# Ten sample units instead of eight, with small units at both ends, and y stored as one row

**Profile.** The page is one execution under the profiler, slowest core; times in us unless marked ns, Lnnn a source line. Parts: engine busy times, 40 slices in busy tenths (PEclk is TensorE's granted clock), DMA queues, the critical chain, the costliest instruction groups (busy, mean ns, idle before and its releaser), DMA issues.

```text
span 356.2 us, 4141 instructions
## 1 busy us (share of the span) xinstructions
PE 303.8 (85%) x1638; PEld 134.7 (38%) x1638; DVE 287.5 (81%) x148; ACT 88.8 (25%) x167; POOL 235.4 (66%) x236
## 2 busy tenths in 40 slices
PE   0019759599999998999999998999899989999990
PEld 0019423143324334343334355433343554432370
DVE  1000589599999999999999998999999989978900
ACT  1001011440109002801080119110810172015020
POOL 4757747798774977897779776977892029405700
PEclk9999989989999999999999999999999999999997
DMA  6506996977980997099609974789279656000000
GB/s 208 138 6 214 401 419 168 387 285 288 422 345 1 318 430 304 6 362 421 266 5 353 382 148 171 260 289 409 99 280 429 92 241 236 2 2 0 0 2 0
DMA packets 21413, 78.25 MB, mean 220 GB/s; under 512 B 10545, under 2 KB 15409, under 8 KB 17170
## 3 DMA queue, kind: packets, MB, share of 16 engines
q1 hardware_dynamic: 10322, 75.35, 57.1%
q0 software_dynamic: 4096, 1.06, 2.3%
q10 hardware_dynamic: 6976, 1.58, 2.2%
HBM read 76.39 MB, written 1.57 MB: 219 GB/s over the span
## 4 chain that ended last, share of the span: by engine, by line
PE 46%; DVE 17%; POOL 12%; issue 11%; DMA 7%; ACT 4%; SPq 1%; ACTq 0%; DVEq 0%; POOLq 0%
PE acc L617 36%; POOL gath L303 8%; DVE ring L548 7%; DVE ring L534 5%; DMA x0sh_own<-x_scratch 4%; PE x_ps L617 3%; DVE x0sh_own L563 3%; POOL x0sh_own L333 3%; PE aux L736 2%; DVE x0sh_shared L563 2%; ACT x_sb L373 2%; DMA x_scratch<-x_t 1%; PE aux L636 1%; POOL relu_z L311 1%; ACT x_ps L373 1%
## 5 line engine op out<-in xcount | busy, mean ns | idle before, releaser
L617 PE MATMUL acc<-ring,w_sb 128*64 128x512 f32 x640 | 146.3, 604 | 12.8 <-DVE ring L534 7.8
L303 POOL DMA_INDIRECT gath<-table,rows_sb x128 | 121.2, 947 | 43.4 <-issue 34.6
L548 DVE TENSOR_TENSOR ring<-x0sh_own,x_ps 128x2048 f32<-128x2048 f32 x48 | 106.1, 2278 | 0.0
L333 POOL TENSOR_TENSOR x0sh_own<-x0sh_own,x_sb 128x1024 f32<-128x1024 f32 x34 | 79.7, 2377 | 38.4 <-ACT x_sb L373 38.4
L617 PEld LDWEIGHTS acc<-ring,w_sb 128*64 128x64 f32 x640 | 53.3, 139 | 96.4 <-issue 74.2
L617 PE MATMUL acc<-x0sh_own,w_sb 128*64 128x512 f32 x336 | 75.0, 594 | 0.0
L563 DVE TENSOR_TENSOR x0sh_own<-x0sh_own,x_ps 128x2048 f32<-128x2048 f32 (+1 forms) x30 | 65.5, 2243 | 0.0
L534 DVE TENSOR_TENSOR ring<-x0sh_own,aux 128x2048 f32<-128x2048 f32 x16 | 35.9, 2279 | 34.8 <-DMA x0sh_own<-x_scratch 31.0
L373 ACT ACTIVATE x_ps<-acc 64x512 f32<-64x512 f32 x62 | 35.3, 570 | 85.7 <-PE acc L617 63.1
L617 PEld LDWEIGHTS acc<-x0sh_own,w_sb 128*64 128x64 f32 x336 | 23.7, 137 | 44.4 <-issue 42.3
L548 DVE TENSOR_TENSOR ring<-x0sh_shared,x_ps 128x2048 f32<-128x2048 f32 x16 | 35.8, 2278 | 0.0
(11 more groups left out here) (51 smaller groups left out, 122.2 us busy)
## 6 DMA issues: line engine op xcount, KB each, us to landing
x0sh_own<-x_scratch SPq DMA_DIRECT2D x23, 2048.0 KB, 14.3
x0sh_shared<-x_scratch SPq DMA_DIRECT2D x8, 2048.0 KB, 7.7
x0rep<-x_scratch SPq DMA_DIRECT2D x8, 512.0 KB, 7.4
gath<-table,rows_sb POOLq DMA_INDIRECT x128, 6.3
x0sh_own<-x_scratch SPq DMA_DIRECT2D x2, 1024.0 KB, 8.9
w_sb<-w SPq DMA_DIRECT2D x2, 512.0 KB, 6.5
x_scratch<-x_t ACTq DMA_DIRECT2D x8, 128.0 KB, 2.0
x0far<-x_scratch SPq DMA_DIRECT2D x8, 128.0 KB, 7.4
```

The source lines that it names most:

```text
L303: pool.indirect_dma_start(out=gath[p % 2][:, D * jj:D * jj + D], out_offset=None, in_=table, in_offset=bass.IndirectOffsetOnAxis(ap=rows_s ...
L333: nc.gpsimd.tensor_tensor(chunk, chunk, x2_sb[:], ALU.mult).then_inc(p2_pool, 1)
L548: nc.vector.tensor_tensor(ring[:, turn % RING, :, :], x0_chunks(q, GC * g, GC), x1_bc, ALU.mult).then_inc(ring_ready, 1)
L617: last = nc.tensor.matmul(to[64 * t:64 * t + 64, :], w, prod[:, TILE * t:TILE * t + TILE], start=start, stop=stop)
```

**Old kernel.**

| | before |
|---|---|
| time, median of 3 | 358.99 us |
| profiled execution's own time | 358.82 us |
| its span | 356.2 us |
| TensorE matmul (PE) busy | 303.8 us (85%) |
| VectorE (DVE) busy | 287.5 us (81%) |
| GpSimd (POOL) busy | 235.4 us (66%) |
| ScalarE (ACT) busy | 88.8 us (25%) |
| mean granted TensorE clock | 0.983 |
| shifted slots, DRAM to SBUF, 2048 KB | 14.3 us from issue to landing (median) |
| x0 to the scratch, 128 KB | 2.0 us from issue to landing (median) |

**Computes.**

```python
e = jnp.stack([tbl_0[ids[:, 0]], tbl_1[ids[:, 1]], ...], axis=1)   # (512, 32, 16)
x0 = xk = e
outs = []
for W in (W0, W1, W2):                     # (32, 32, 64), (32, 64, 64), (32, 64, 64)
    xk = relu(einsum('bmd,bhd,mhk->bkd', x0, xk, W))
    outs.append(sum(xk, axis=2))
h = concatenate([*outs, dense_ctx], axis=1)            # (512, 208)
h = maximum(h @ W_top1 + b_top1, 0.0)                  # (512, 512)
h = maximum(h @ W_top2 + b_top2, 0.0)                  # (512, 256)
y = h @ W_top3                                         # (512, 1)
```

**Patch.** The 512 samples are cut into ten units: 32, 32, six of 64, 32, 32 samples. The small units use the same buffers and ring slots with half the columns (a unit's width is 512 or 1024), and eight gathers instead of sixteen. The z sums of the first two and last two small units together make the last MLP block. Unit 1 is gathered right behind unit 0 and transposed ahead of layer 0 of unit 0, and the unused matmuls between go from 48 to 32. The two first chunks of every unit are loaded by a DMA of their own. All of unit 0's layer-2 chunks are multiplied by VectorE. GpSimd's gathers are dealt out anew (2, 4, then 3 at each of four points of a unit). y is computed as one row of 128 in one partition, and stored as 512 contiguous bytes, where it was one column over 128 partitions. The longer pieces of the diff that only rename or pass the width are left out.

```diff
-BS = PAIR // D
+UNITS = (32, 32, 64, 64, 64, 64, 64, 64, 32, 32)
+FIRST_FULL = 2
...
-        y_sb = sb("y_sb", [P, NB])
+        y_sb = sb("y_sb", [1, NB * P])
...
-        x0_ps = aux[:, TILE + 2 * P:PAIR]
-        y_ps = aux[:, TILE:TILE + 1]
+        y_ps = aux[0:1, TILE:TILE + P]
...
-        def x0_chunks(q, c, n):
-
+        def x0_ps(u):
+
+            return aux[:, TILE + 2 * P:TILE + 2 * P + FJS[u] * D]
+
+        def x0_chunks(u, c, n):
+
+            w = width(u)
             if c < NC - LC:
-                return x0sh_own[q][:, c:c + n, :]
-            return x0sh_shared[:, c - (NC - LC):c - (NC - LC) + n, :]
+                return x0sh_own[u % 2][:, c * w:(c + n) * w].rearrange("p (c w) -> p c w", w=w)
+            c -= NC - LC
+            return x0sh_shared[:, c * w:(c + n) * w].rearrange("p (c w) -> p c w", w=w)
+
+        def ring_slot(u, turn):
+
+            return ring[:, turn % RING, :, 0:width(u)]
...
         def pool_chunks(p):
 
-            return (2, 3, 8, 9, 11) if p >= NP - 2 else (2, 3, 8, 9)
+            if p == 0:
+                return ()
+            return (2, 3, 8, 9, 11) if p >= NU - 3 else (2, 3, 8, 9)
 
         def dve_chunks(p):
 
-            if p == NP - 1:
+            if p == NU - 1:
                 return ((12, 1), (13, 1), (14, 2), (0, 2), (4, 2), (6, 2), (10, 1))
-            return ((14, 2), (0, 2), (4, 2), (6, 2), (10, 1 if p == NP - 2 else 2))
+            if p == 0:
+                return tuple((c, GC) for c in (14, *range(0, NC - LC, GC)))
+            return ((14, 2), (0, 2), (4, 2), (6, 2), (10, 1 if p >= NU - 3 else 2))
...
             def load_own(p, g):
                 if p >= 2:
-                    sp.wait_ge(p2_used, NL * (p - 2) + g + 2)
-                load_shifts(p, LC * g, LC, own_in[p % 2][g])
+                    sp.wait_ge(p2_used, NL * (p - 2) + (min(2 * g + 3, NL) if width(p) > width(p - 2) else g + 2))
+                if g == 0:
+                    load_shifts(p, 0, GC, first_in[p % 2])
+                    load_shifts(p, GC, LC - GC, own_in[p % 2][0])
+                else:
+                    load_shifts(p, LC * g, LC, own_in[p % 2][g])
...
             pool.wait_ge(rows_ready, 1)
-            gather(FJ)
-            pool.wait_ge(transposed, 1)
-            gather(4)
-            pool.wait_ge(x0_stored[0], 32)
-            gather(4)
-            pool.wait_ge(rep_in, 16)
+            gather(FJS[0])
+            pool.wait_ge(rows_ready, 2)
+            gather(FJS[1])
             gather(8)
-            for p in range(NP):
-                more = 4 if p == 0 else 3
+            for p in range(NU):
+                step = {0: 2, 1: 4}.get(p, 3)
                 pool.wait_ge(ring_ready, layer1_turn(p, 0) + 1)
                 if p == 0:
                     sum_z(0, 0)
-                gather(more)
+                gather(step)
                 pool.wait_ge(ring_ready, layer1_turn(p, 2) + 1)
-                if 1 <= p < NP - 1:
+                if 1 <= p < NU - 1:
                     sum_z(p - 1, 2)
-                gather(more)
+                gather(step)
+                if p < 2:
+                    far_products(p + 1)
                 pool.wait_ge(ring_ready, layer1_turn(p, 4) + 1)
-                gather(more)
+                gather(step)
                 pool.wait_ge(ring_ready, layer1_turn(p, 6) + 1)
-                gather(more)
-                if p + 1 < NP:
+                if 2 <= p < NU - 1:
                     far_products(p + 1)
-                layer2(p)
-                if p == NP - 1:
+                gather(step)
+                if pool_chunks(p):
+                    layer2(p)
+                if p == NU - 1:
                     break
                 sum_z(p, 1)
-                if p + 1 < NP:
-                    sum_z(p + 1, 0)
-                gather(4)
+                sum_z(p + 1, 0)
+                if p:
+                    gather(4)
...
+                if p:
+                    act.wait_ge(ring_ready, layer0_turn(p - 1, G0 - 1) + 1)
+                for t in range(width(p) // TILE):
...
             def finish_y(i):
                 act.wait_ge(y_mm, i + 1)
-                nc.scalar.activation(y_sb[:, i:i + 1], y_ps, ACT.Copy).then_inc(y_ready, 1)
+                nc.scalar.activation(y_sb[:, P * i:P * i + P], y_ps, ACT.Copy).then_inc(y_ready, 1)
                 act.wait_ge(y_ready, i + 1)
-                act.dma_start(y[i * P:i * P + P, :], y_sb[:, i:i + 1]).then_inc(y_out, 16)
+                act.dma_start(bass.AP(y.tensor, P * i, [[P, 1], [1, P]]), y_sb[:, P * i:P * i + P]).then_inc(y_out, 16)
 
             copy_x0(0)
             copy_rep(0)
+            copy_x0(1)
             layer0_done(0)
             act.wait_ge(mlp_in, 8 * 16)
...
+            def over_tiles(x, p, n):
+
+                w = width(p) // 2
+                tiles = x[:].rearrange("p (t w) -> p t w", w=TILE)[:, :, 0:w]
+                return tiles.unsqueeze(1).broadcast_to([P, n, 2, w])
+
+            def by_tile(chunks, p):
+
+                return chunks.rearrange("p c (t w) -> p c t w", t=2)
...
-                    nc.vector.tensor_tensor(ring[:, turn % RING, :, :], x0_chunks(q, GC * g, GC), x1_bc,
-                                            ALU.mult).then_inc(ring_ready, 1)
+                    nc.vector.tensor_tensor(by_tile(ring_slot(p, turn), p), by_tile(x0_chunks(p, GC * g, GC), p),
+                                            over_tiles(x1_ps, p, GC), ALU.mult).then_inc(ring_ready, 1)
...
             nc.vector.memset(mlp_in_2d[K:K + ND + 1, :, :], 1.0).then_inc(ones_set, 1)
             dve.wait_ge(ids_in, 16)
             dve.wait_ge(base_in, 16)
-            nc.vector.tensor_tensor(rows_sb[:], ids_sb[:], base_sb[:].unsqueeze(1).broadcast_to([P, NP, FJ]),
+            small, at = FJS[0], sum(FJS[:FIRST_FULL])
+            nc.vector.tensor_tensor(rows_sb[:, 0:small], ids_sb[:, 0:small], base_sb[:, 0:small],
                                     ALU.add).then_inc(rows_ready, 1)
+            for lo, hi, n, base in ((small, at, small, base_sb[:, 0:small]),
+                                    (NJ - at, NJ, small, base_sb[:, 0:small]),
+                                    (at, NJ - at, FJ_MAX, base_sb[:, small:])):
+                last = nc.vector.tensor_tensor(rows_sb[:, lo:hi].rearrange("p (u j) -> p u j", j=n),
+                                               ids_sb[:, lo:hi].rearrange("p (u j) -> p u j", j=n),
+                                               base.unsqueeze(1).broadcast_to([P, (hi - lo) // n, n]), ALU.add)
+            last.then_inc(rows_ready, 1)
...
             def mlp_y(i):
                 pe.wait_ge(h2_ready, i + 1)
                 for c in range(C2):
-                    last = nc.tensor.matmul(y_ps, h2[:, c, :], wt3_sb[:, c:c + 1], start=(c == 0), stop=(c == C2 - 1))
+                    last = nc.tensor.matmul(y_ps, wt3_sb[:, c:c + 1], h2[:, c, :], start=(c == 0), stop=(c == C2 - 1))
                 last.then_inc(y_mm, 1)
 
             pe.wait_ge(ident_in, 16)
             transpose_x0(0)
-            keep_busy(48, acc[1])
+            keep_busy(32, acc[1])
+            transpose_x0(1)
             pe.wait_ge(w0_sym, 1)
             layer0(0)
...
                 begin_unit(p, 2)
-                for n in range(DEFERRED if p == NP - 2 else NG):
-                    if n == 1 and p + 2 < NP:
-                        pe.wait_ge(ring_ready, layer0_turn(p + 1, G0 - 1) + 1)
+                for n in range(DEFERRED if p == NU - 2 else NG):
+                    if p + 2 < NU and n == (5 if p == 1 else 1):
                         transpose_x0(p + 2)
                     if n == 3 and q == 0 and i:
```

More of the change, by code:

```diff
@@ L30 @@
 FG = P // HALF
-FC = PAIR // FG
+FC_MAX = PAIR // FG
 ROWS = M + HALF
 SLOT = ROWS * PAIR
-FJ = M // 2
+FJ_MAX = M // 2
+FJS = tuple(M * n // P for n in UNITS)
 H1 = 512
@@ L42, in slot_shift, with width, first_gather, mlp_block @@
     return (FIRST_SHIFT + i) % NC
+def width(u):
+    return D * UNITS[u]
+def first_gather(u):
+    return sum(FJS[:u])
+def mlp_block(u):
+    if UNITS[u] == 64:
+        return (u - FIRST_FULL) // 2, 64 * ((u - FIRST_FULL) % 2)
+    return sum(UNITS) // P - 1, 32 * sum(n == 32 for n in UNITS[:u])
+def mlp_stage(u):
+    return ((u - FIRST_FULL) // 2, (u - FIRST_FULL) % 2) if u >= FIRST_FULL else (0, 0)
 def build(nc, fold, row_base, dense_t, ids, table, w0_fwd, w0_bwd, w1, w2, w_top1, b_top1, w_top2, b_top2, w_top3, eye, y):
-    NP = ids.shape[1]
-    NB = NP // 2
+    NU = len(UNITS)
+    NB = sum(UNITS) // P
+    NJ = sum(FJS)
     ND = dense_t.shape[0]
@@ L63, in sem @@
             return ctx.enter_context(nc.semaphore(name))
[L65 to L68, removed]
+        ids_sb = sb("ids_sb", [P, NJ], I32)
+        base_sb = sb("base_sb", [P, FJS[0] + FJ_MAX], I32)
+        rows_sb = sb("rows_sb", [P, NJ], I32)
+        gath = [sb(f"gath{q}", [P, FJ_MAX * D]) for q in range(2)]
         ident = sb("ident", [P, P])
@@ L71, in build @@
```

(127 more changed lines are left out.)

170 lines of the change are left out of this document (88 added, 82 removed).

**Estimate beforehand.** VectorE's multiplies were taken to bound the kernel from about 50 us on. The terms -17.0 + 2.3 + 5.2 + 2.4 - 3.0 - 1.7 - 4.5 + 2.0 = -14.3 gave 344.7 us, range 339.5 to 351.5.

**After the run.** New time over old: 0.9877, so faster.

The changed kernel takes 354.18 us (median of four, 353.8 to 355.21) beside 358.87 for the kernel before: a ratio of 0.9877, 95% interval 0.9839 to 0.9915, so some 4 to 5 us faster (4.4 by the ratio, 4.7 by the medians). Forecast were 344.7 us and a range of 339.5 to 351.5; the time is 2.7 us above the range. Measured again on another chip the ratio is 0.9838 (0.9772 to 0.9905). The kernel before took 358.76 to 361.39 us on the four chips used here, so in what follows times are compared within one chip, or as ratios to the kernel before there.

The account below looks back on a forecast made before the run.

Parts of the forecast that it names:

- the tail: End of layer 2: TensorE's last 7.09 us halve, -3.0 us, and the wait for x2 before it shrinks, -1.7 us.
- The start: Before layer 1: eight gathers saved and half the samples start it 17.0 us earlier; less layer 0 done costs 2.3 later.
- smaller instructions over both ends: VectorE: four small units in place of two large ones add some 34 instructions of 152 ns fixed part, +5.2 us.
- unit 0's layer 2: Unit 0 on VectorE: its layer 2 lies wholly there, two more multiplies, +2.4 us.
- joints: Between small units: new stalls, where GpSimd has 20 gathers and four products in unit 1, +2.0 us.
- The rival named beforehand: Units 2 and 3: GpSimd's unit 1 work delays them, VectorE waits 15 us more, about 360 us; slower given 0.05.
- The store of y: End of the span: 7.7 us from issue with 128 pieces of 4 bytes, perhaps 3 as one row, -4.5 us.

**Why the prediction was wrong.**

**The main cause.** The small units at the end give back what the rest of the change wins ahead of them, so the change is worth no more than its row for y. With y as one row and nothing else changed the kernel took 353.70 us, 0.979 of the kernel before; the full change stood at 0.988 and 0.984. With small units at the start alone, and the row, it took 347.23 us, 6.5 us less than with the row alone on the same chip. With small units at the end alone, and the row, it took 354.89 us. There TensorE took 89.76 us in place of 84.01 from layer 2 of the unit with which 384 samples are done to the last z fold, where the MLP of the tail begins: 5.75 us lost. In the changed kernel's first trace the same stretch took 91.98 us, 2.0 of them for MLP matmuls that the kernel with the row alone runs ahead of it, so 6.0 us were lost; in its second trace, in which the clock did not fall, 4.3 (90.29 us).

**The step that failed: the tail.** The forecast took 3.0 us off because the last unit's 7.09 us of layer 2 on TensorE would halve, and 1.7 for a shorter wait before it. They did halve (3.67 us). But in the kernel before TensorE was full on the whole way there. The last two stretches up to the last z fold (length, then busy PE, PEld, DVE, ACT, POOL, granted clock):

```profile
255.53:292.38 36.85, 35.67 (x194) 17.37 (x194) 35.37 (x18) 11.45 (x24) 14.26 (x15) 1.00 0.84 252
292.38:339.73 47.35, 46.82 (x232) 17.77 (x232) 41.50 (x26) 9.97 (x19) 25.75 (x16) 1.00 0.12 45
```

TensorE was busy for 46.82 of the last 47.35 us. An engine that is full has no exposed latency to cut: the half that left the last unit came back in the unit before. In its place came costs at the joint, where a unit of 32 samples follows one of 64. They are read from the kernel with small units at the end only. TensorE starts layer 2 of a unit when ScalarE has read the layer-1 accumulator for the last time, and ScalarE's reads take 5.4 us (280.19 to 285.56 in the changed kernel). Meanwhile TensorE works on layer 0 of the next unit. That fills 4.2 us when it has 64 samples and 2.1 when it has 32. The wait grew from 1.18 to 3.28 us, and a second of 1.37 came at the next joint: 3.5 us of idle time. Behind the 3.28 us, 4 us ran at a mean granted clock of 0.59, that is partly at 1.2 GHz where 2.4 had been granted before: 1.6 us. Of the 5.75 us some 0.6 is left, which may be the price of more and smaller matmuls (582 for 422). In the full change, with ScalarE freeing the accumulator earlier, the wait fell to 1.58 us and the stretch from there to the last z fold got 1.05 us shorter, or 2.7 against the trace in which the clock had fallen. Some 3.2 us stay lost even then (89.24 us for the stretch of 91.98 and 90.29, the 2.0 us of MLP matmuls included).

**What bounds the kernel.** The forecast read VectorE as the bound from one stretch in which it was busy for all of 36.00 us. That held up to about 214 us. From there on VectorE waited in the kernel before as well (0.95, 0.37, 1.49 and 3.67 us ahead of its layer-2 multiplies), while TensorE was busy for 35.67 of 36.85 us in the first of the two rows above. So the sum should have been made for both engines. That the time is read at the end, where the bounding engine is another one, is what turned two expected gains into nothing.

**The start** was forecast at -17.0 + 2.3, with +5.2 for smaller instructions over both ends, +2.4 for unit 0's layer 2 and +2.0 for joints: about -7.7 with half of the 5.2. It measured -6.5. That the sum is near is partly luck, for the pieces were off. And it is not shown that the small units brought it. A kernel without small units at the start, but with the separate DMA for the first two chunks of each unit, reached layer 2 of the unit with which 384 samples are done at 252.47 us, where the one with small units at the start did at 251.29 and the one with the row alone at 257.43. Layer 1 began 12.4 us earlier and not 17.0: TensorE stood 4.82 us in front of unit 1's transpose, whose last gather, issued at 23.69 us, let it go only at 30.30. Little hung on this miss: with that transpose moved behind layer 0, layer 1 began 2.9 us earlier, but VectorE reached unit 2 at 66.15 us as against 66.40, and the layers ended 0.7 us earlier in the trace. The time was 353.82 us, as with the row alone on that chip. What holds up unit 2 is GpSimd's rate, 32 gathers at 1.25 us each until it is whole. VectorE's multiplies took 6.1 us more (284.1 to 290.2, summed over their groups), of 7.6 forecast.

**The rival named beforehand**, that GpSimd's work in unit 1 would hold all up by 15 us, was real in kind and small in size: TensorE waited 3.3 us for GpSimd's products of unit 1, and at most 1.9 us at a time for gathers behind unit 1's.

**The store of y** was forecast at -4.5 us and brought more. From its issue to the end of the span it is 1.5 us for one row of 512 bytes, where it was 7.7 for 128 pieces of 4 bytes: 6.2 us. By the times the row alone is worth 7.7 us on its chip (5.5 to 9.4 by the interval). Some 0.5 us of that lies outside the span: a run's time exceeds its span by 2.2 to 2.6 us with the column and by 1.8 to 2.2 with the row. The Trainium skill (DMA: Bandwidth & Descriptors, Specifications) says that below 512 B the engine does a read-modify-write; the trace agrees in direction, with 7.2 us or more to landing for the column, and does not show the mechanism. No landing is recorded for the row's store. The same page (Anatomy of one DMA — SWDGE (gpsimd) path) names a fixed cost of about 2.0 us for a DMA that GpSimd issues. This store is issued by ScalarE, and no run here shows its fixed cost; the span ends 1.5 us behind its issue.

The sum by these readings is -6.2 - 6.5 + 5.75 = -7.0 us, where the forecast had -4.5 - 7.7 - 2.1 = -14.3 (the tail's -4.7 with the other half of the 5.2). The time fell by 4.7 us on the first chip and by 6.8 on the second, so 2.3 us stay open on the first. The tail is 7.9 us of the gap between the two sums, and the other terms are within 2 us of theirs. The first two traces, before and after, show the same on their own. Up to layer 2 of that unit (384 samples) the changed kernel was ahead by 5.4 us, 2.0 of them for the MLP matmuls still to come; then it lost 6.0, and the layers ended 2.5 us later. The store won 6.2.

**What to carry to other kernels.**

Before splitting work finer at the end, read which engine is busy there: if it is full, a smaller last piece moves its work and adds its joints, and only what lies behind the last busy stretch (a store of many tiny pieces, a latency with nothing beside it) is won. Where one stage hides another engine's reads of a buffer, as layer 0 hides ScalarE's reads of the accumulator here, halving that stage uncovers the reads in full. Test the two ends of such a change apart: here the edits at the start with the row were worth 6.5 us more than the row, and both ends with the row were worth nothing more. And test a small edit that rides along, as the separate DMA does here, by itself.

**What the runs showed of the hardware.**

- Behind a wait of 3.28 us TensorE's granted clock fell in three traces (mean 0.57, 0.59 and 0.62 over the next 4 us; 8 matmuls of 512 columns in 3.42 to 3.63 us) and stayed full in a fourth with the same wait (1.00, 1.94 us). Behind waits of 1.2 and 1.6 us at that place it stayed full. The length of one wait does not settle it. In front of layer 0 of unit 2, a wait of 3.38 us was followed by 1.00 over 4 us (accumulator freed earlier), and waits of 3.15 and 3.71 us by 0.64 and 0.65 (unit 1's transpose moved, and the changed kernel measured again). In the changed kernel's first trace two waits in a row, of 2.75 and 0.57 us, came with 0.65 from 79.66 to 83.66 us. The Trainium skill (TensorE: Matmul & The Clock Gate, Part 1) holds that the clock falls after idle time and that the moment is not tied to the kernel's start, so the same kernel can come out either way; the four traces agree with that. It may be behind the spread of the changed kernel's times too (351.06 to 355.02 us), against 351.0 to 351.92 us with the shorter wait; this was not tested.
- A gather took longer while much else was in flight. In the changed kernel unit 1's last gather let its transpose go 6.6 us after the issue (23.69 to 30.30 us), while unit 0's 4 MB of slots were being loaded. In the kernel before unit 0's last gather, with no slots being loaded, let its transpose go 2.4 us after the issue (22.69 to 25.14). No run varied the load alone.
